# Stores of the output on another queue, a third tile buffer, and earlier loads of x

### Which function is being tuned?

```python
def reference(x, ...):                     # x: (2, 4096, 4096) f32
    xn = _layernorm(x, axis=-1)
    return x + _L0_attn_ref(xn, ...) + _L0_ffn_ref(xn, ...)

def _L0_attn_ref(x, Wq, bq, Wk, bk, Wv, bv):   # D = 128, 32 heads, 8 kv heads
    q = einsum('bse,edh->bsdh', x, Wq) + bq
    k = repeat(einsum('bse,edh->bsdh', x, Wk) + bk, 4, axis=-1)
    v = repeat(einsum('bse,edh->bsdh', x, Wv) + bv, 4, axis=-1)
    scores = einsum('bsdh,bseh->bsde', q, k) / sqrt(D)   # 128x128 within one token
    attn = softmax(scores, axis=-1)
    return einsum('bsde,bseh->bsdh', attn, v).reshape(...)

def _L0_ffn_ref(x, weight, bias, lora_A, lora_B, lora_start_indices):
    y = einsum('bsd,od->bso', x, weight) + bias
    # plus a rank 16 LoRA term whose adapter is chosen by the batch index
    return y + where(use_lora, lo, 0)
```

### What was edited?

- The stores of the output move from GpSimd's queue to SyncE's. The store of tile t is issued after the q and k loads of the last chunk of tile t+2 (the last two at the end).
- `xasm` has three buffers with a semaphore each; GpSimd only loads. The first buffer is set apart for the whole kernel, and tile 0's load does not wait for the end of the feed-forward stage.
- `qst` and `kst` have three buffers in place of four, and `tmpa` one in place of two.
- The buffers of the normalization no longer share memory with those of the adapter selection, and SyncE's loads of x start without the three waits.

```diff
@@ -81,6 +81,7 @@
         tmp1 = sbl("tmp1", [1, 4], F32)
         epsc = sbl("epsc", [P, 1], F32)
         vall = sbr("vall", [P, TPC * 9], BF16)
+        xasm_e = sbr("xasm_e", [P, P * 32], F32)
         aselt_guard = nc.sbuf_tensor("aselt", [P, CH * 16], BF16)
         aselt = aselt_guard.__enter__()
         bselt_guard = nc.sbuf_tensor("bselt", [16, 32 * P], BF16)
...
@@ -98,15 +99,22 @@
         WQ = [S(ctx, nc, "WQ0"), S(ctx, nc, "WQ1")]
         BO = [S(ctx, nc, "BO0"), S(ctx, nc, "BO1")]
         XD = [S(ctx, nc, "XD0"), S(ctx, nc, "XD1")]
-        QK = [S(ctx, nc, "QK0"), S(ctx, nc, "QK1"),
-              S(ctx, nc, "QK2"), S(ctx, nc, "QK3")]
-        OD = [S(ctx, nc, "OD0"), S(ctx, nc, "OD1")]
+        QK = [S(ctx, nc, "QK0"), S(ctx, nc, "QK1"), S(ctx, nc, "QK2")]
+        OD = [S(ctx, nc, f"OD{i}") for i in range(3)]
+        XS = [S(ctx, nc, f"XS{i}") for i in range(3)]
         SQ = S(ctx, nc, "SQ")
         TEN = S(ctx, nc, "TEN")
         SCA = S(ctx, nc, "SCA")
         VEC = S(ctx, nc, "VEC")
 
         block = ctx.enter_context(nc.Block())
+
+        p1ctx = ExitStack()
+        xt = [p1ctx.enter_context(nc.sbuf_tensor(f"xt{i}", [P, 4096], F32)) for i in range(2)]
+        sqscr = p1ctx.enter_context(nc.sbuf_tensor("sqscr", [P, 4096], F32))
+        xnt_ = [p1ctx.enter_context(nc.sbuf_tensor(f"xn{i}", [P, 4096], BF16)) for i in range(2)]
+        lnst = p1ctx.enter_context(nc.sbuf_tensor("lnst", [P, 80], F32))
+        tr_ps = [p1ctx.enter_context(nc.psum_tensor(f"tr_ps{i}", [P, 512], BF16)) for i in range(2)]
 
         with nc.sbuf_tensor("a_all", [P, CH * 48], BF16) as a_all, \
              nc.sbuf_tensor("bslab", [16, 32 * P], BF16) as bslab:
...
@@ -255,9 +253,6 @@
 
             @block.sync
             def _(sy):
-                sy.wait_ge(GQ.h, p0_gq)
-                sy.wait_ge(BS.h, 48)
-                sy.wait_ge(VEC.h, p0_vec)
                 for tt in range(NT):
                     if tt >= 2:
                         sy.wait_ge(SCA.h, p1_norm_mark[tt - 2])
...
@@ -620,29 +616,25 @@
             vmark_tile[tt] = nv
         p5_vec_end = nv
 
-        sq_xasm = {}
-        nq = SQ.n
-        for tt in range(NT):
-            nq += 32
-            sq_xasm[tt] = nq
-        p5_sq_end = nq
-
         def qk_mark(cki):
-            return 32 * (cki // 4 + 1)
+            return 32 * (cki // 3 + 1)
+
+        def xs_mark(tt):
+            return 32 * (tt // 3 + 1)
 
         def od_mark(tt):
-            return 32 * (tt // 2 + 1)
+            return 32 * (tt // 3 + 1)
 
         with ExitStack() as p5ctx:
             def p5sb(n_, s_):
                 return p5ctx.enter_context(nc.sbuf_tensor(n_, s_, BF16, side="right"))
-            qst = [p5sb(f"qst{i}", [NJ, 32 * P]) for i in range(4)]
-            kst = [p5sb(f"kst{i}", [NJ, 32 * P]) for i in range(4)]
+            qst = [p5sb(f"qst{i}", [NJ, 32 * P]) for i in range(3)]
+            kst = [p5sb(f"kst{i}", [NJ, 32 * P]) for i in range(3)]
             ebf = [p5sb(f"ebf{i}", [P, 32 * P]) for i in range(2)]
-            xasm = [p5ctx.enter_context(nc.sbuf_tensor(f"xasm{i}", [P, P * 32], F32, side="right"))
-                    for i in range(2)]
-            tmpa = [p5ctx.enter_context(nc.sbuf_tensor(f"tmpa{i}", [P, 512], F32, side="right"))
-                    for i in range(2)]
+            xasm = [xasm_e] + [
+                p5ctx.enter_context(nc.sbuf_tensor(f"xasm{i}", [P, P * 32], F32, side="right"))
+                for i in range(1, 3)]
+            tmpa = [p5ctx.enter_context(nc.sbuf_tensor("tmpa0", [P, 512], F32, side="right"))]
             rdb = p5ctx.enter_context(nc.sbuf_tensor("rdb", [P, 32], F32, side="right"))
             s_ps = [p5ctx.enter_context(nc.psum_tensor(f"s_ps{i}", [P, 512], F32)) for i in range(2)]
             a_ps = [p5ctx.enter_context(nc.psum_tensor(f"a_ps{i}", [P, 512], F32)) for i in range(2)]
...
@@ -656,38 +648,45 @@
                 sy.wait_ge(SCA.h, p4_sca_end)
                 if taps:
                     sy.wait_ge(SQ.h, tap_xnT_sq)
+
+                def emit_out(tt):
+                    sy.wait_ge(VEC.h, vmark_tile[tt])
+                    for hf in range(2):
+                        sy.dma_start(
+                            out=out_d[tt * P + hf * 64: tt * P + (hf + 1) * 64, :]
+                            .rearrange("t (d h) -> d t h", h=32),
+                            in_=xasm[tt % 3][:, hf * 2048:(hf + 1) * 2048]
+                            .rearrange("d (t h) -> d t h", h=32)).then_inc(OD[tt % 3].h, 16)
+                        OD[tt % 3].n += 16
+
                 for cki in range(4 * NT):
-                    if cki >= 4:
-                        sy.wait_ge(TEN.h, ten_schunk(cki - 4))
+                    if cki >= 3:
+                        sy.wait_ge(TEN.h, ten_schunk(cki - 3))
                     t0 = (cki // 4) * P + (cki % 4) * 32
-                    sy.dma_start(out=qst[cki % 4][:].rearrange("j (t d) -> j t d", t=32),
-                                 in_=scr5[0:8, t0:t0 + 32, :]).then_inc(QK[cki % 4].h, 16)
-                    sy.dma_start(out=kst[cki % 4][:].rearrange("j (t d) -> j t d", t=32),
-                                 in_=scr5[8:16, t0:t0 + 32, :]).then_inc(QK[cki % 4].h, 16)
-                    QK[cki % 4].n += 32
+                    sy.dma_start(out=qst[cki % 3][:].rearrange("j (t d) -> j t d", t=32),
+                                 in_=scr5[0:8, t0:t0 + 32, :]).then_inc(QK[cki % 3].h, 16)
+                    sy.dma_start(out=kst[cki % 3][:].rearrange("j (t d) -> j t d", t=32),
+                                 in_=scr5[8:16, t0:t0 + 32, :]).then_inc(QK[cki % 3].h, 16)
+                    QK[cki % 3].n += 32
+                    if cki % 4 == 3 and cki // 4 >= 2:
+                        emit_out(cki // 4 - 2)
+                emit_out(NT - 2)
+                emit_out(NT - 1)
 
             @block.gpsimd
             def _(g):
-                g.wait_ge(SCA.h, p4_sca_end)
                 for tt in range(NT):
-                    if tt >= 2:
-                        g.wait_ge(OD[tt % 2].h, od_mark(tt - 2))
+                    if tt == 1:
+                        g.wait_ge(SCA.h, p4_sca_end)
+                    if tt >= 3:
+                        g.wait_ge(OD[tt % 3].h, od_mark(tt - 3))
                     for hf in range(2):
                         g.dma_start(
-                            out=xasm[tt % 2][:, hf * 2048:(hf + 1) * 2048]
+                            out=xasm[tt % 3][:, hf * 2048:(hf + 1) * 2048]
                             .rearrange("d (t h) -> d t h", h=32),
                             in_=x_in[tt * P + hf * 64: tt * P + (hf + 1) * 64, :]
-                            .rearrange("t (d h) -> d t h", h=32)).then_inc(SQ.h, 16)
-                        SQ.n += 16
-                    assert SQ.n == sq_xasm[tt]
-                    g.wait_ge(VEC.h, vmark_tile[tt])
-                    for hf in range(2):
-                        g.dma_start(
-                            out=out_d[tt * P + hf * 64: tt * P + (hf + 1) * 64, :]
-                            .rearrange("t (d h) -> d t h", h=32),
-                            in_=xasm[tt % 2][:, hf * 2048:(hf + 1) * 2048]
-                            .rearrange("d (t h) -> d t h", h=32)).then_inc(OD[tt % 2].h, 16)
-                        OD[tt % 2].n += 16
+                            .rearrange("t (d h) -> d t h", h=32)).then_inc(XS[tt % 3].h, 16)
+                        XS[tt % 3].n += 16
 
             @block.tensor
             def _(t):
...
@@ -751,7 +750,7 @@
             def _(v):
                 v.wait_ge(SCA.h, p4_sca_end)
                 for tt in range(NT):
-                    v.wait_ge(SQ.h, sq_xasm[tt])
+                    v.wait_ge(XS[tt % 3].h, xs_mark(tt))
                     for sub in range(8):
                         vs = tt * 8 + sub
                         v.wait_ge(TEN.h, ten_osub(vs // 2, vs % 2))
```

More of the change, by code:

```diff
@@ L213, in build @@
         p1_nmr_mark = [None] * NT
[L215 to L225, removed]
+        if True:
             def STT(tt, i):
@@ L349, in build @@
             p1_ten_end, p1_sca_end = TEN.n, SCA.n
+        p1ctx.close()
         p2_ten0, p2_sca0 = TEN.n, SCA.n
@@ L697, in _ @@
                         cki = tt * 4 + ck
-                        t.wait_ge(QK[cki % 4].h, qk_mark(cki))
+                        t.wait_ge(QK[cki % 3].h, qk_mark(cki))
                         for g in range(8):
@@ L707, in _ @@
                                     s_ps[gidx % 2][:, k4 * P:(k4 + 1) * P],
-                                    kst[cki % 4][:, ts * P:(ts + 1) * P],
-                                    qst[cki % 4][:, ts * P:(ts + 1) * P],
+                                    kst[cki % 3][:, ts * P:(ts + 1) * P],
+                                    qst[cki % 3][:, ts * P:(ts + 1) * P],
                                     start=True, stop=True)
@@ L762, in _ @@
                             .unsqueeze(2).broadcast_to([P, 16, 32])
```

(13 more changed lines are left out.)

### What did one profiled run look like?

The page is one execution under the profiler, slowest core; times in us unless marked ns, Lnnn a source line. Parts: engine busy times, 40 slices in busy tenths (PEclk is TensorE's granted clock), DMA queues, the critical chain, the costliest instruction groups (busy, mean ns, idle before and its releaser), DMA issues.

```text
span 2005.7 us, 20256 instructions; the slowest of 8 cores (2000.2 to 2005.7 us)
## 1 busy us (share of the span) xinstructions
PE 1388.4 (69%) x8705; PEld 690.3 (34%) x8705; DVE 270.1 (13%) x291; ACT 498.8 (25%) x497; POOL 229.7 (11%) x127
## 2 busy tenths in 40 slices
PE   0023999999999999978999999997413404404402
PEld 0012444444444444434444444443302303303302
DVE  4597000000000000000000000000312302302303
ACT  0255010000000233343232323334302303303201
POOL 2000111111111111100111111110111111111121
PEclk9999999999999999988999999997555555555555
DMA  4642587787887877864868687875343353353353
GB/s 37 148 133 78 45 82 71 76 84 68 80 78 70 84 72 76 84 85 67 81 64 82 65 80 67 76 72 53 51 71 59 50 82 53 51 86 53 49 84 43
DMA packets 376983, 144.77 MB, mean 72 GB/s; under 512 B 367600, under 2 KB 367632, under 8 KB 375824
## 3 DMA queue, kind: packets, MB, share of 16 engines
q0 software_dynamic: 342208, 118.31, 56.2%
q1 hardware_dynamic: 34688, 25.17, 5.5%
HBM read 207.20 MB, written 20.97 MB: 114 GB/s over the span
## 4 chain that ended last, share of the span: by engine, by line
PE 58%; issue 14%; DMA 11%; DVE 10%; POOL 3%; ACT 3%; POOLq 0%; DVEq 0%; ACTq 0%; SPq 0%
PE qk_ps L416 30%; PE f_ps L562 22%; DMA xasm<-x_in 5%; DMA wsl<-wall 3%; PE s_ps L706 3%; POOL out L685 2%; DVE xasm L774 2%; DVE lnst L277 2%; DVE lnst L272 2%; DVE sqscr L273 2%; PE a_ps L723 2%; ACT ebf L745 1%; POOL xasm L676 1%; DMA qkscr<-tsb 1%; DVE tmpa L763 1%
## 5 line engine op out<-in xcount | busy, mean ns | idle before, releaser
L416 PE MATMUL qk_ps<-xnT,wsl 128*128 128x512 bf16 x3072 | 666.8, 380 | 2.0 <-DMA wsl<-wall 1.1
L562 PE MATMUL f_ps<-xnT,wsl 128*128 128x512 bf16 x2048 | 449.3, 380 | 2.1 <-ACT tsb L513 1.8
L416 PEld LDWEIGHTS qk_ps<-xnT,wsl 128*128 128x128 bf16 x3072 | 300.6, 98 | 368.0 <-issue 9.3
L723 PE MATMUL a_ps<-vall,ebf 128*128 128x32 bf16 x1024 | 60.6, 188 | 350.0 <-DVE tmpa L763 350.0
L562 PEld LDWEIGHTS f_ps<-xnT,wsl 128*128 128x128 bf16 x2048 | 198.2, 98 | 250.9 <-issue 17.8
L745 ACT ACTIVATE ebf<-s_ps 128x512 bf16<-128x512 f32 x256 | 139.1, 594 | 439.6 <-PE s_ps L706 439.4
L758 DVE RECIPROCAL rdb<-b_ps 128x16 f32<-128x16 f32 x64 | 16.2, 254 | 1637.9 <-DMA xasm<-x_in 1584.0
L592 ACT ACTIVATE ffno<-f_ps,fb_sb 128x512 f16<-128x512 f32 x64 | 152.5, 2627 | 299.3 <-PE f_ps L567 299.3
L723 PEld LDWEIGHTS a_ps<-vall,ebf 128*128 128x128 bf16 x1024 | 56.9, 104 | 357.1 <-issue 357.1
L706 PE MATMUL s_ps<-qst,kst 8*128 8x128 bf16 x1024 | 135.6, 298 | 49.1 <-ACT ebf L745 39.1
L389 POOL DMA_DIRECT2D wsl<-wall x48 | 80.5, 1678 | 721.3 <-PE qk_ps L416 721.3
(11 more groups left out here) (63 smaller groups left out, 432.4 us busy)
## 6 DMA issues: line engine op xcount, KB each, us to landing
wsl<-wall POOLq DMA_DIRECT2D x80, 1024.0 KB, 12.2
xt<-x_in SPq DMA_DIRECT2D x8, 2048.0 KB, 9.7
xasm<-x_in POOLq DMA_DIRECT2D x16, 1024.0 KB, 11.5
out<-xasm POOLq DMA_DIRECT2D x16, 1024.0 KB, 12.4
qkscr<-tsb SPq DMA_DIRECT2D x16, 256.0 KB, 2.6
qst<-qkscr SPq DMA_DIRECT2D x32, 64.0 KB
kst<-qkscr SPq DMA_DIRECT2D x32, 64.0 KB
a_all<-ah POOLq DMA_DIRECT2D x1, 384.0 KB, 9.0
```

The source lines that it names most:

```text
L416: mm = t.matmul(qk_ps[bank + half][:], wsl[ft % 2][:, c * P:(c + 1) * P], xnT[:, c * TPC + half * 512: c * TPC + (half + 1) * 512], start= ...
L562: t.matmul(f_ps[bank + half][:], wsl[ft % 2][:, c * P:(c + 1) * P], xnT[:, c * TPC + half * 512: c * TPC + (half + 1) * 512], start=(c == ...
L723: t.matmul(a_ps[vs % 2][:, (ts % 16) * 32:(ts % 16) * 32 + 32], ebf[cki % 2][:, ts * P:(ts + 1) * P], vrep, start=True, stop=True)
```

### How fast was the old version?

| what | us |
|---|---|
| time, median of 3 runs | 2006.91 (2006.58 to 2007.35) |
| the profiled execution's own time | 2007.31 |
| its span, slowest of 8 cores (2000.2 to 2005.7) | 2005.7 |
| TensorE busy (matmul) | 1388.4 (69%) |
| ScalarE busy | 498.8 (25%) |
| VectorE busy | 270.1 (13%) |
| GpSimd busy | 229.7 (11%) |
| VectorE's wait for the loads of `xasm`, in front of L758 | 1584.0 |

### What did the forecast say?

The prediction took one GpSimd queue alternating stores and loads to bound the attention stage. From 2007 us it subtracted 256 there and 12 in the opening: 1739, called 1740 us, range 1690 to 1840.

### What happened to the run time?

Faster: a run takes 15.3% less time than it did.

The changed kernel takes 1699.05 us, the median of 8 runs (1697.18 to 1702.37); the kernel before took 2007.1 us beside it. The ratio is 0.8467, 95% interval 0.8458 to 0.8477: 308 us less.

A forecast was written before the change was run, and what follows sets the result against it.

The forecast's parts named there:

- the opening: Kernel start: x load no longer held back, but a_all and small loads share the engines; 12 us gain, ceiling 17.
- the bound of the attention stage: Attention stage: one GpSimd queue alternates stores and loads; VectorE waits 51.87 us for x, period 76.5 us.
- Tile 0: Attention stage, first tile: no longer waits until 1418.50 for its load; can start near 1397.
- The cycle over two tiles: Attention stage from tile 3: store 32 + load 25 + work 28 = 85 us per two tiles, about 43 a tile.
- The mis-sized term: Stores on SyncE's queue: 16 us each, 32 us a tile, estimated from 0.49 us to issue 256 pieces.
- The load: Attention stage, load of x in the two-tile sum: 25 us.
- the last two stores: End of the kernel: tile 7 ends near 1707, these stores end near 1750 instead of 2005.7.
- tile 3: Attention stage: store 0 goes at 1452, and this tile, whose load waits for a store, starts at 1509.
- The way to slower: SyncE's queue: 128-byte pieces make sixteen stores take 36 us each, not 12.4; ends at 2028, 2016 with opening; slower 0.03.
- The side case of stores as fast as on the old queue: Attention stage: if stores run as on the old queue, the time is near 1708 us; no separate chance given.
- the q and k loads behind the stores: SyncE's queue: chunk loads have three buffers, 18 us of cover; their stall is part of the same 43 us a tile.

### Why was the prediction right?

The main cause of the 308 us: in the attention stage x is loaded ahead on one queue while the output is stored on another. Before, two stores and two loads of about 12.5 us each stood in GpSimd's queue between a tile's last add and the next tile's first instruction on VectorE, so a tile (128 tokens) took 76.5 us; now it takes 39.2. Each half of the cure was run alone. The kernel before, less 31.6 us for the opening and the first tile's load, is 1976 us (an estimate from the two traces). Loads ahead with everything on GpSimd's queue gave 1792.37 us; the stores on SyncE's queue, with each load still held until the tile before was finished, gave 1835.27; both together 1699.05, or 1683.48 with the store sent one tile later instead of two. Either half alone buys 184 or 141 us, the two together 277 to 292, so neither half does it alone. Not shown is whether two queues are needed or only SyncE's in place of GpSimd's: loads and stores both on SyncE's queue were not tried, and the last tile's two stores took 16.2 us there against 25.4 on GpSimd's.

- The prediction named as the bound of the attention stage the one GpSimd queue that alternates stores and loads, and VectorE's wait of about 51 us a tile as its price. That was right: 268.2 of the 309.6 us of span came between the first tile's start and the last tile's end, at an unchanged granted clock of 0.50.
- Tile 0, the first, was said to start near 1397 instead of 1418.5, before the opening's gain. It started at 1386.9, which is 1398 with the 11.1 us of the opening added back: 20.5 us gained where 21.5 were forecast.
- The opening was said to give 12 us, not the 17 of the wait, because `a_all` would share the engines with x. `a_all` landed 9.1 us later (23.62 against 14.56); the attention stage began 11.1 us earlier, and with the three waits put back in front of the first loads the kernel took 1707.62 us, 8.6 more.
- The cycle over two tiles (a store sent two tiles late, then the load that waits for it, then a tile of work) was said to bound tiles 3 to 7. The chain of waits of the changed kernel shows it link by link:

```profile
1522.37 22.61 DMA out<-xasm
...
1545.64 2.75 POOL xasm L684
1548.39 13.25 issue
1561.64 12.73 DMA xasm<-x_in
1574.90 0.70 DVE tmpa L762
```

  The store takes 22.6 us, the load from its issue to the next tile's start 29 us, and the other 26 of 77.2 us are the work of a tile. Sent one tile earlier, the store left this chain and the kernel took 1683.48 us; with the early store but two buffers in place of three the two-tile cycle was back, 80.2 us, and the kernel took 1707.22.
- The mis-sized term is the store. It was put at 16 us for each half tile, 32 a tile, by scaling the 0.49 us that SyncE took to issue 256 pieces up to 8,192. Measured: 18 to 23 us a tile for the three stores on the chain of waits, 25 and 28 us for two beside it, and 16.2 us for a tile's two stores alone. The issue time of a small transfer did not scale: SyncE issued both halves in 7.48 us when nothing else ran. The load was put too low, 25 us against 27 to 31. The cycle came to 77 to 80 us, not 85, which is 17 us less from tile 0 to tile 7's end; from there the last two stores took 16 us, not 43, which is 27 less. Less 2 us by which tile 0 started later than forecast, these make 42 us, within 1 us of the distance from the forecast 1740 to 1699.05; the time is still in the range 1690 to 1840.
- That tile 3 came where it was forecast is luck: 1509 was said, and 1497.32 with the 11.1 us of the opening added back is 1508.4. The first store was sent 6 us later than forecast, and the load that waited for it took 6 us more than forecast, while the store itself took 19 us in place of 32.
- The way to slower, sixteen stores of 36 us each in SyncE's queue, did not occur: a half-tile store took 8 to 14 us. The side case of stores as fast as on the old queue, near 1708 us, came nearest to the outcome.
- That the q and k loads behind the stores would be no more than part of the cycle was right for this kernel: apart from the first of the stage, TensorE never waited for them. They bind as soon as the store is sent earlier: TensorE then waited 38.4 us for them behind the stores, and not at all with these loads on ScalarE's queue, where the kernel took 1657.67 us.

Open is what slows a load of half a tile from 12.7 to 15.3 us when stores run beside it all the time: the engines, the memory or the packets of the other queue. No run tests it. The traces have a hint: with the q and k loads on ScalarE's queue the engines moved 150 GB/s from 1449 to 1610 us, hardly more than the 145 GB/s that two stores alone reached on SyncE's queue, so little may have been left to gain there from the order of the transfers.

### What carries over to other kernels?

When a queue carries both what the next tile needs and what the last tile leaves, write down the order in which its transfers stand, and count the ones between the end of one tile and the start of the next. Two cures add up only in part: let the load run ahead (a buffer more, or a store sent sooner, which here made two buffers nearly as good as three with the late store, 1707.22 us against 1699.05), and put loads and stores on different queues (184 and 141 us alone here, 292 together). Then look for what now stands behind the moved transfer in its new queue; here, with the store sent early, moving the small q and k loads away was worth another 26 us.

### What did the runs show of the hardware?

In these kernels GpSimd's queue left gaps that SyncE's did not. The last tile's two stores of 1 MB, first in the kernel before (GpSimd's queue, 1980 to 2005.7), then in the changed kernel (SyncE's, 1680 to 1696); digits are tenths of the engines' time in 40 slices:

```profile
DMA  0000039999998999641000000697989999994400
GB/s 0 0 0 0 0 51 140 140 121 134 115 134 108 128 147 128 108 121 57 0 0 0 0 0 0 96 147 108 147 108 128 121 128 128 140 134 96 128 26 0
```

```profile
DMA  0089999999999999999899999999999999999920
GB/s 0 1 137 145 145 146 144 146 144 144 145 147 145 146 144 145 145 147 145 125 161 145 146 145 145 145 146 145 146 145 144 145 145 145 146 145 145 146 30 0
```

In flight GpSimd's queue moves some 125 GB/s and SyncE's 145, but GpSimd's also stands still for about 3 us before the first store and 4 us between the two (five and six slices of 0.64 us that read 0): 25.4 us for the pair from the first issue, against 16.2. The Trainium skill, "DMA: Bandwidth & Descriptors", section "Issuing engines are not separate DMA queues", says that initiating transfers from several engines only saves the time that the sequencer needs to initiate them. This case does not bear that out: with the stores on GpSimd's queue beside the loads the kernel took 1792.37 us, with the stores on SyncE's 1699.05, and these 93 us are more than the 44 us in which GpSimd issued the sixteen stores (2.76 us each). Whether the second queue or SyncE's shorter gaps earned them is not shown. The same section of the Trainium skill says that transfers of all issuing engines run on the same 16 engines and interleave; that part fits, since loads beside stores took 15.3 us in place of 12.7.

The share of the engines in the profile was no measure of what they had left. In the run with the store sent one tile later the queues' shares of the stretch 1449 to 1640 were:

```profile
q1 hardware_dynamic: 98083, 13.88, 74.3%
q0 software_dynamic: 2687, 10.35, 37.2%
```

They add up to 111.5% of the 16 engines' time, so the recorded times of packets of different queues overlap. Another 26 us were to be had from there, and the mean rate rose from 129 to 150 GB/s; so the 0.94 read in the changed kernel, at 120 GB/s, did not mean full either.
